# A perceiver layer on one core: the last value product cut in column parts, latent work regrouped, cross-attention in pairs of units

### What is the reference?

```python
# x (16, 64, 512), ctx (16, 1601, 128), mask (64, 1601), all float32
x = x + xattn(layernorm(x), ctx, ctx, mask)   # 32 heads of 16, 8 key/value heads (4 query heads share one)
x = x + latent_attention(layernorm(x))        # 128 heads, scores from 4 content and 64 rope columns
x = x + ffn_fp8(layernorm(x))                 # 512 -> 1792 -> 512
# xattn: scores = q k^T / 4 + mask; softmax over the 1601 keys; times v
# latent_attention: per head scores of 64 x 64, softmax, times a value of width 4; then @ Wo
```

### What does the change do?

In cross-attention the thirteenth context tile's value product is cut into four parts of 64 columns, one in each column group of TensorE. Units go in pairs: both value products run in one block, the fold of both runs in another, the evacuations by ScalarE and VectorE handle 512 columns for two units, and the short seventh chunk moves to the middle. Exponentials get a third buffer. GpSimd's split of the keys is made and stored in smaller pieces. In the latent stage the scores of both heads of a pair run in one block right after the pair's own rope projection, the value products of both heads in another, and the orders of VectorE and ScalarE follow.

```diff
@@ phase_latent_attention, TensorE
-            def score(q, s, h):
-                if h == 0:
-                    pe.wait_ge(c_loaded[s], 32 * (q - s) + 64)
-                ready = rope_act if h == 0 else rope_dve
+            def score(q, s):
+                pe.wait_ge(c_loaded[s], 32 * (q - s) + 64)
                 for half in range(2):
-                    pe.wait_ge(ready[half], q + 1)
-                wait_count(pe, shifted[h], q)
-                for b in range(BATCH):
-                    tok = slice(b * SEQ, (b + 1) * SEQ)
-                    rows = slice((b % 2) * SEQ, (b % 2 + 1) * SEQ)
-                    last = nc.tensor.matmul(score_ps[h][rows, b // 2, :], q_rows[h][s][:, tok], k_rows[h][s][:, tok],
-                                            start=True, stop=True)
-                last.then_inc(scored[h], 1)
+                    pe.wait_ge(rope_act[half], q + 1)
+                    pe.wait_ge(rope_dve[half], q + 1)
+                    for h in range(2):
+                        if half == 0:
+                            wait_count(pe, shifted[h], q)
+                        for b in range(half * PAIRS, (half + 1) * PAIRS):
+                            tok = slice(b * SEQ, (b + 1) * SEQ)
+                            rows = slice((b % 2) * SEQ, (b % 2 + 1) * SEQ)
+                            last = nc.tensor.matmul(score_ps[h][rows, b // 2, :], q_rows[h][s][:, tok],
+                                                    k_rows[h][s][:, tok], start=True, stop=True)
+                        if half == 1:
+                            last.then_inc(scored[h], 1)
             def turn(q, h):
                 pe.wait_ge(exped[h], q + 1)
@@ -548,22 +555,19 @@
                 if new:
                     rope(q, s, 0)
                 if not (first or second):
-                    values(q - 2, s, 0)
-                if not first and old:
-                    score(q - 1, 1 - s, 0)
-                if not (first or second):
                     back(q - 2, 0)
-                    turn(q - 2, 1)
-                if new:
-                    rope(q, s, 1)
-                if not (first or second):
-                    values(q - 2, s, 1)
-                if not first and old:
-                    score(q - 1, 1 - s, 1)
-                if not (first or second):
                     back(q - 2, 1)
                 if not first and old:
                     turn(q - 1, 0)
+                if new:
+                    rope(q, s, 1)
+                if not first and old:
+                    turn(q - 1, 1)
+                if new:
+                    score(q, s)
+                if not first and old:
+                    values(q - 1, 1 - s, 0)
+                    values(q - 1, 1 - s, 1)
@@ VectorE
             def step(q, s, first=False, second=False, new=True, old=True, piece=None, j=0):
-                mid = not (first or second)
+                if not first and old:
+                    for h in range(2):
+                        row_max(q - 1, h)
+                        shift(q - 1, h)
+                if piece is not None:
+                    weights(piece, j, ((0, 1, 2), (5, 6))[s])
                 if new:
                     rope_copy(q, s, 0)
-                if not first and old:
-                    row_max(q - 1, 0)
-                if mid:
-                    inverse(q - 2, 0)
-                    output(q - 2, 0)
-                if not first and old:
-                    shift(q - 1, 0)
-                if piece is not None:
-                    weights(piece, j, ((0, 1, 2), (5, 6))[s])
-                if mid:
-                    turned_copy(q - 2, 1)
+                if not (first or second):
+                    for h in range(2):
+                        inverse(q - 2, h)
+                        output(q - 2, h)
                 if new:
                     rope_copy(q, s, 1)
                 if not first and old:
-                    row_max(q - 1, 1)
-                if mid:
-                    inverse(q - 2, 1)
-                    output(q - 2, 1)
-                if not first and old:
-                    shift(q - 1, 1)
+                    turned_copy(q - 1, 1)
                 if piece is not None:
                     weights(piece, j, ((3, 4), (7, 8))[s])
@@ ScalarE
             def step(q, s, first=False, second=False, new=True, old=True):
-                if new:
-                    rope_copy(q, s, 0)
+                if not first and old:
+                    exp(q - 1, 0)
                 if not (first or second):
                     take(q - 2, 0)
-                if not first and old:
-                    exp(q - 1, 0)
-                if new:
-                    rope_copy(q, s, 1)
-                if not (first or second):
                     take(q - 2, 1)
                 if not first and old:
                     exp(q - 1, 1)
+                if new:
+                    rope_copy(q, s, 0)
+                if not first and old:
                     turned_copy(q - 1, 0)
+                if new:
+                    rope_copy(q, s, 1)
@@ phase_cross_attention, GpSimd: split in six parts, each third stored when it is made
...
@@ SyncE: values loaded and outputs stored by pairs
...
@@ buffers
-        probsT = [sb(f"probsT{i}", [P, NT, 2 * P]) for i in range(2)]
+        probsT = [sb(f"probsT{i}", [P, NT, 2 * P]) for i in range(3)]
-        outT = [sb(f"outT{i}", [OUT_ROWS, 2 * P]) for i in range(2)]
+        outT = sb("outT", [OUT_ROWS, 4 * P])
-        outslot = [sb(f"outslot{i}", [P, 2, HD]) for i in range(2)]
+        outslot = [sb(f"outslot{i}", [P, 4, HD]) for i in range(3)]
@@ TensorE
-            def turn(i, k, h):
-                j = (2 * k + h) % 4
-                pe.wait_ge(moved, 2 * i + h + 1)
-                for ch in range(FULL_CHUNKS):
-                    chunk = h * FULL_CHUNKS + ch
+            def turn(i, k, chunks):
+                for chunk in chunks:
+                    if chunk == 0:
+                        pe.wait_ge(moved, 2 * i + 1)
+                    elif chunk == TAIL:
+                        pe.wait_ge(moved, 2 * i + 2)
                     wait_count(pe, exped, CHUNKS * i + chunk - RING + 1)
-                    for q in range(4):
-                        at = (4 * ch + q) * P
-                        last = nc.tensor.transpose(tring[:, ring_at(k + 1, chunk), q * P:(q + 1) * P],
-                                                   shift[j][:, at:at + P], ident[:])
+                    if chunk == TAIL:
+                        at = (NT - 1) * P
+                        for h in range(2):
+                            last = nc.tensor.transpose(tring[0:LAST_T, ring_at(k + 1, chunk), h * P:(h + 1) * P],
+                                                       shift[(2 * k + h) % 4][:, at:at + LAST_T], ident[:])
+                    else:
+                        h, ch = divmod(chunk, FULL_CHUNKS + 1)
+                        for q in range(4):
+                            at = (4 * ch + q) * P
+                            last = nc.tensor.transpose(tring[:, ring_at(k + 1, chunk), q * P:(q + 1) * P],
+                                                       shift[(2 * k + h) % 4][:, at:at + P], ident[:])
                     last.then_inc(t_ready, 1)
-            def turn_last(i, k):
-                chunk = CHUNKS - 1
-                pe.wait_ge(exped, CHUNKS * i + chunk - RING + 1)
-                at = (NT - 1) * P
-                for h in range(2):
-                    last = nc.tensor.transpose(tring[0:LAST_T, ring_at(k + 1, chunk), h * P:(h + 1) * P],
-                                               shift[(2 * k + h) % 4][:, at:at + LAST_T], ident[:])
-                last.then_inc(t_ready, 1)
-            def pv(i, k):
+            def pv(i, k, pair):
                 s = k % 2
                 pe.wait_ge(v_loaded[s], 8 * (i - s) + 16)
-                wait_count(pe, o_done, 2 * i)
+                if s == 0:
+                    wait_count(pe, o_done, pair)
                 pe.wait_ge(exped, CHUNKS * i + CHUNKS)
-                for tile in range(NT):
-                    rows = P if tile < NT - 1 else LAST_T
+                pt, lo = probsT[k % 3], 2 * P * s
+                for tile in range(NT - 1):
                     at = 32 * (tile % COL_TILES)
-                    last = nc.tensor.matmul(opsum[at:at + HD + 1, 0:2 * P], vslot[s][0:rows, tile, :],
-                                            probsT[s][0:rows, tile, :], start=(tile < COL_TILES),
-                                            stop=(tile >= NT - COL_TILES))
+                    nc.tensor.matmul(opsum[at:at + HD + 1, lo:lo + 2 * P], vslot[s][:, tile, :], pt[:, tile, :],
+                                     start=(tile < COL_TILES), stop=False)
+                for part in range(COL_TILES):
+                    at = 32 * part
+                    cols = slice(part * LAST_COLS, (part + 1) * LAST_COLS)
```

(249 more changed lines are left out.)

### What did one profiled run look like?

One profiled execution on the slowest core, in us unless ns is written; L12 is line 12 of the kernel. 1 busy time (PEld: TensorE's weight loads), 2 busy tenths in 40 slices (PEclk: granted clock), 3 DMA queues, 4 the chain that ended last, 5 costly groups with the idle time before them and its releaser, 6 DMA issues. The chain is left out here.

```text
span 2013.3 us, 45528 instructions
## 1 busy us (share of the span) xinstructions
PE 1911.3 (95%) x16192; PEld 1179.1 (59%) x16192; DVE 1244.3 (62%) x2123; ACT 831.1 (41%) x1888; POOL 670.0 (33%) x670
## 2 busy tenths in 40 slices
PE   3899999999999999999799999999999999899998
PEld 3566666666666666666355555555555555455544
DVE  7555555555555555554457777777777775369874
ACT  5455555555555555555322222222222222132111
POOL 4666666676677666663100000000000000000000
PEclk9899999999999999999899999999999999799999
DMA  4333333343333333331321111211111111020000
GB/s 142 95 109 99 93 110 114 109 116 113 114 108 111 97 92 115 110 97 44 109 78 56 61 61 52 69 52 56 42 53 42 51 37 32 0 74 6 11 11 16
DMA packets 119340, 148.77 MB, mean 74 GB/s; under 512 B 49088, under 2 KB 81472, under 8 KB 119296
## 3 DMA queue, kind: packets, MB, share of 16 engines
q1 hardware_dynamic: 113152, 115.45, 19.7%
q0 software_dynamic: 6144, 32.79, 4.8%
HBM read 106.50 MB, written 35.40 MB: 70 GB/s over the span
## 5 line engine op out<-in xcount | busy, mean ns | idle before, releaser
L1442 DVE CUSTOM_DVE_ANT_0 shift<-scores,maskrow 128x1601 f32<-128x1601 f32 x256 | 467.7, 1827 | 401.6 <-PE scores L1348 401.6
L1483 ACT ACTIVATE probsT<-tring 128x512 f32<-128x512 f32 (+1 forms) x896 | 452.5, 573 | 380.7 <-PE tring L1361 380.7
L1264 POOL TENSOR_SCALAR shift<-shift,negmax 128x1601 f32<-128x1601 f32 x256 | 411.2, 1607 | 300.3 <-DVE negmax L1442 298.5
L504 PE MATMUL rope_ps<-xT,wslot 128*128 128x512 f32 x1024 | 462.2, 594 | 4.0 <-DMA wslot<-in_wq_rope 4.0
L1361 PE MATMUL tring<-ident,shift 128*128 128x128 f32 x3072 | 390.1, 277 | 0.0
L1361 PEld LDWEIGHTS tring<-ident,shift 128*128 128x128 f32 x3072 | 332.3, 141 | 69.9 <-issue 54.4
L504 PEld LDWEIGHTS rope_ps<-xT,wslot 128*128 128x128 f32 x1024 | 185.3, 191 | 190.6 <-issue 190.5
L485 POOL COPY vpair<-vnat 64x32 f32 (+1 forms) x256 | 53.0, 207 | 698.7 <-PE out_ps L537 645.8
L1384 PE MATMUL opsum<-probsT,vslot 128*17 128x256 f32 (+1 forms) x3328 | 243.1, 381 | 7.9 <-ACT outslot L1495 1.6
L1348 PE MATMUL scores<-kslot,qslot 96*128 96x512 bf16 (+1 forms) x1024 | 218.7, 336 | 21.9 <-DVE negmax L1442 6.0
L691 ACT ACTIVATE aprobs<-aprobs 128x512 f32<-128x512 f32 x128 | 80.6, 630 | 355.4 <-DVE aprobs L614 355.4
(11 more groups left out here) (150 smaller groups left out, 1941.2 us busy)
## 6 DMA issues: line engine op xcount, KB each, us to landing
kparts_scratch<-kpart POOLq DMA_DIRECT2D x48, 400.2 KB, 4.6
kslot<-kparts_scratch SPq DMA_DIRECT2D x128, 150.1 KB
wslot<-in_wq_rope SPq DMA_DIRECT2D x64, 256.0 KB, 2.8
vslot<-in_ctx_v SPq DMA_DIRECT2D x128, 110.5 KB, 5.3
kfull<-in_ctx_kT POOLq DMA_DIRECT2D x16, 800.5 KB, 8.9
kslot<-kparts_scratch SPq DMA_DIRECT2D x128, 100.1 KB
wdeq_scratch<-wdone SPq DMA_DIRECT2D x28, 256.0 KB, 2.0
wslots<-wdeq_scratch SPq DMA_DIRECT2D x28, 256.0 KB, 2.8
```

The lines of the kernel that those rows point to most:

```text
L504: last = nc.tensor.matmul(rope_ps[half][:], wslot[s][:, ch, :], xT[:, ch, half * 512:(half + 1) * 512], start=(ch == 0), stop=(ch == DC - 1))
L1264: g.tensor_scalar(shift[j][:, 0:CTX_LEN], shift[j][:, 0:CTX_LEN], -1.0, negmax[:, j:j + 1], ALU.mult, ALU.add).then_inc(moved, 1)
L1442: v.tensor_tensor_reduce(out=shift[j][:, 0:CTX_LEN], in0=sc_flat[:, 0:CTX_LEN], in1=maskrow[:], scale=-1.0, scalar=3.0e38, op0=ALU.add, op ...
L1483: a.activation(dst, src, ACT.Exp).then_inc(exped, 1)
```

### How fast was the old version?

| | before |
|---|---|
| median of 3 runs | 2016.0 us (2015.59 to 2017.11) |
| profiled execution | 2014.89 us |
| its span | 2013.3 us |
| TensorE busy | 1911.3 us (95%) |
| VectorE busy | 1244.3 us (62%) |
| ScalarE busy | 831.1 us (41%) |
| GpSimd busy | 670.0 us (33%) |
| TensorE busy, 300 to 600 us (cross-attention) | 292.74 of 300 us |
| TensorE busy, 1030 to 1400 us (latent attention) | 370.00 of 370 us |
| granted TensorE clock, mean | 0.987 |

### Faster or slower?

Change in run time: +2.2%.

The change made the kernel slower: 2060.2 us (2057.19 to 2063.05, 4 runs) against 2016.55 us (2015.59 to 2018.02, 4 runs), a ratio of 1.0216 with a 95% interval of 1.0197 to 1.0234. The forecast was 1943 us.

The account below looks back on a forecast made before the run. The prediction took TensorE to bound the kernel in both stages. Savings of 54 us in cross-attention and 19 us in the latent stage, together 73 us, gave 1943 us, with a range of 1915 to 1985 us.

Parts of the forecast that it names:

- The prediction's first step: Both stages: TensorE is busy nearly throughout and sets the pace, so what the change saves of its instructions lies on the path.
- Cross-attention, 54 us forecast: Cross-attention: savings in value products, entries into them and the fold sum to 0.85 us per pair, times 64 pairs.
- The value products: Cross-attention: the last tile's round, cut in four parts side by side, saves 0.25 us per unit, 0.5 us per pair.
- The four scores of a pair: Cross-attention: one entry less per pair from scores into the value product saves about 0.25 us.
- the fold: Cross-attention: the fold, run once per pair, is allowed a saving of 0.1 us.
- The latent stage, 19 us forecast: Latent stage: fewer changes between kinds of matmul save 0.15 us per half, 0.3 us times 64 steps.
- The strongest way to the other side: Latent steps: values wait for both heads' copies behind VectorE's queue; TensorE idle 1.5 us each, 96 us, 2058 us; slower 0.08.

### Why was the prediction wrong?

The main cause of the slowdown is one that the prediction did not price: the change also stretches GpSimd's split of the next batch entry's keys (into three bfloat16 thirds) from units 0 to 3 of a batch entry to units 0 to 5, so that its last third is stored two units later, and the 800 KB load of further keys behind that store is issued later too. SyncE's queue waits for the store before it loads the next key slots, and everything behind it in the queue comes late. Fifteen times, once at each border between two batch entries, TensorE waited for values, 113.4 us in all, and worked at half clock after each. With the six parts kept but packed into units 0 to 3, the changed kernel took 1913.95 us instead of 2060.2 us; with four parts stored after unit 5 it took 2059.72 us, with four stored after unit 3 1940.86 us; and the kernel before with the late split alone took 2105.8 us instead of 2016.0 us. The first two of these pairs keep the number of parts and move only when the stores and the load behind them are issued; that is worth 146 and 119 us.

Point by point:

- The prediction's first step was that TensorE sets the pace in both stages, so that what the change saves there lies on the path. This is the step that failed. It held for the stretch between two batch entries and not across their border. TensorE was 95% busy in the kernel before only because keys and values arrived in time; the prediction took that as given, though the diff changes when the keys are stored. The free time on GpSimd (33% busy) was no measure of how late its last store may be.
- The size of a border. One border costs 7.56 us of waiting and, as the mean of 15, 2.33 us for the value products and what follows at the lower clock, 148 us for all. The price comes from four things in a row, seen in one border of the trace: the store was issued at 586.68 us, the key slots could be loaded from 589.49 us, the values' loads behind them were issued at 592.10 us, when the product could have begun at about 593.2 us, and they took 9.0 us to land where the median is 5.6 us. Part of that is the 800 KB load of keys issued 1.1 us before them: at the last border, where there is none, the values landed after 6.5 us and TensorE waited 5.32 us, against 7.7 us as the mean of the other 14.
- The order in the queue. With the values' loads put ahead of the wait for the keys, the kernel took 2009.36 us: the values came in time and the scores waited for their slots instead, 66.2 us. That moves part of the loss and takes 51 us of it away; storing earlier takes 146 us away.
- Cross-attention, 54 us forecast from 0.85 us per pair. The mechanism was right and the term too small: a pair went from 14.02 to 12.74 us, 1.28 us, or 82 us for 64 pairs. The value products gave 0.69 us (0.5 forecast): after three rounds of four tiles in 1.31 us, the divided tile's eight instructions take 0.12 us when another product follows. The four scores of a pair gave 0.39 us (0.25 forecast), the fold 0.45 us (0.1 forecast, 1.26 us for two against 0.81 us for one of both), and the transposes took 0.25 us back.
- The Trainium skill, "TensorE: Matmul & The Clock Gate", in "Part 3: Packing small matmuls — row/col tiling", says that small matmuls placed in different column groups run at the same time; the 0.12 us for four quarters of a tile agrees.
- The latent stage, 19 us forecast. The rope projections ran for 684.3 us instead of 705.1 us, 21 us, so the term was right. With this stage alone regrouped the kernel before took 1983.17 us instead of 2016.0 us, 33 us less, since its end, from the last projection to the feed-forward stage, also went from 21.8 to 10.0 us; that was not forecast.
- The strongest way to the other side, TensorE idle 1.5 us in each latent step for 96 us, named the wrong place. Its 2058 us lies near the measured time by accident: the latent stage became faster.

That the changed kernel with four parts stored in time took 1940.86 us, close to the forecast of 1943 us, is in part accident too: the pairs saved more than forecast, and 15 waits of about 1.4 us for GpSimd, with the lower clock after them, took some of it back. The smaller parts of the change remove these waits (5.0 us are left when they are stored in time); their lateness costs more than that.

On the clock: in the 8.8 us around a wait the granted clock fell to 0.72 (0.92 in the first 4.6 us, with TensorE idle from about the first microsecond on), in the 5.5 us after it it was 0.52, which is about 1.2 GHz, and then 1.00 again. After each of the 15 waits the first 24 instructions of the value product took 2.76 us instead of 1.49 us. The Trainium skill, "TensorE: Matmul & The Clock Gate", in "HAM oscillation — how this bites in real kernels", describes matmuls that wait for a DMA in every turn and start each next turn slow; these 15 borders agree with it.

What stays open: what the late store would cost with the load of further keys in time, or the other way round. The DMA engines' share was 1.00 from 592.4 to 597.0 us, and the last border shows that without the load the wait is shorter by 2.4 us, but that is one border, and every run that moved the store moved the load with it. In the kernel before with the late split the load seems to weigh more: there TensorE waited 1.11 us at the last border and 3.7 to 4.9 us at the others.

With the six parts stored in time, cross-attention shortened by 71 us, not by the 82 us of the pair rate. Of the 11 us between them, 7 us lie at 12 borders, where a pair still takes 13.3 us (5.0 us of that are waits for GpSimd), and 2 us come from the 7.01 us of the unit that was read, where the mean is 6.99 us; 2 us are left over.

### What carries over to other kernels?

An engine that is 95% busy bounds the kernel only as long as its inputs arrive; where a diff also moves a producer on an idle engine, look for its consumer's wait in the in-order queue and count how much earlier the load was issued than it was needed. A wait in such a queue delays the loads behind it too, and here changing their order mostly changed which one was late. A large load issued just ahead adds to the delay: TensorE waited 7.7 us beside one of 800 KB, 5.3 us without. Where TensorE idles for several microseconds, add the time after it at half clock to the wait: here 2.3 us to 7.6 us, a third more.

### What did the runs show of the hardware?

The lower clock came after a wait of about 4 us as well as after one of 8 us: in the kernel before with the late split, TensorE stood idle for 4.1 us and the next value product took 3.53 us instead of 1.82 us, at a granted clock of 0.51; after a wait of 1.1 us in the same run the clock stayed at 1.00. With the changed kernel's split put back to four parts it came after some waits of 1.46 us and not after others: the twelve transposes after one took 2.25 us by the profile, after another 1.53 us. On GpSimd, three issues of DMAs in a row took 1.73 us, and a subtraction of two halves (1.72 and 1.74 us) hardly longer than that of the whole (3.26 us).
